# Attention's sums stored through memory in the output projection's layout, and expert results gathered into X

### Which function is being tuned?

```python
x = x + 0.5 * ffn(layernorm(x), wg, W, b)      # top-1 of 8 experts, capacity 512
x = x + attention(layernorm(x), Wq, Wkv, Wo)   # softmax with max, num / (den + 1e-8), then @ Wo.T
x = x + 0.5 * ffn(layernorm(x), wg, W, b)
...
e = jnp.exp(sim - m)
num = jnp.einsum('bhij,bhjd->bhid', e, v)
den = jnp.sum(e, axis=-1, keepdims=True) + eps
out = num / den
```

### What was edited?

Attention: the job "window" is gone. ScalarE adds the denominators' epsilon as a bias while it copies the sums to `osb`. SyncE stores `osb` into `AT`, which now has features on the partitions as the output projection wants its weights, and the denominators into a DRAM tensor. When a group's four windows are stored, the denominators are loaded 128 partitions wide, VectorE takes reciprocals, and they go to DRAM and come back broadcast over 16 rows per head; GpSimd multiplies `AT` by them, one pair of groups at a time. The output stage has no transposes, its weights are loaded during attention, and the last pair's chain of transfers runs in it. Expert layer: plain stores by slot into `Y` on SyncE's queue, and in the projection GpSimd gathers each tile of X from `Y` by its slots, with moments per block of 512 tokens instead of 1024.

```diff
+def store_window(sp, m, g, s, pair, w):
+    for h in range(GH):
+        sp.dma_start(m.AT[s * GF + h * DH:s * GF + (h + 1) * DH, ds(pair * SEQ + w * WIN, WIN)],
+                     m.osb[2 * DH * h:2 * DH * h + DH, :]).then_inc(m.osb_stored, 16)
+    sp.dma_start(m.DENS[ds(g, 1), :, w * WIN:(w + 1) * WIN].rearrange("g h t -> (g h) t"), m.osb[DH:P:2 * DH, :])\
+        .then_inc(m.osb_stored, 16)
...
+def load_recips(sp, m, pair, part):
+    half = SEQ // 2
+    for k in range(2 * GH):
+        sp.dma_start(m.rb[k * DH:(k + 1) * DH, :],
+                     m.RECIPS[ds(pair * 2 + k // GH, 1), k % GH:k % GH + 1, part * half:(part + 1) * half]
+                     .rearrange("g h t -> (g h) t").to_broadcast([DH, half])).then_inc(m.rb_in, 16)
+
+def normalise_window(nc, m, pair, w):
+    rows = m.AT[:, ds(pair * SEQ + w * WIN, WIN)]
+    return nc.gpsimd.tensor_tensor(rows, rows, m.rb[:, w % 2 * WIN:(w % 2 + 1) * WIN], ALU.mult)
...
-            def step(g, s, nxt, nb=None, nh=None):
+            def window_in(g, s, pair, w):
+                wait_alone(sp, o_out, raised(g, WINS, w + 1), passed)
+                store_window(sp, m, g, s, pair, w)
+
+            def step(g, s, nxt, pair, nb=None, nh=None):
+                if not first(g):
+                    window_in(g - 1, 1 - s, pair + (s - 1), WINS - 1)
+                    wait_alone(sp, m.osb_stored, per_group(g, OSB_DMAS * 16 * WINS), passed)
+                    load_dens(sp, m, g - 1)
+                window_in(g, s, pair, 0)
+                if not first(g):
+                    wait_alone(sp, m.rec_done, per_group(g, 1), passed)
+                    store_recips(sp, m, g - 1)
+                    wait_alone(sp, m.rec_stored, per_group(g, 16), passed)
+                    if s == 0:
+                        wait_alone(sp, m.norm_done, per_group(pair - 1, WINS, 1), passed)
+                        load_recips(sp, m, pair - 1, 0)
+                window_in(g, s, pair, 1)
+                if not first(g) and s == 0:
+                    wait_alone(sp, m.norm_done, per_group(pair - 1, WINS, 3), passed)
+                    load_recips(sp, m, pair - 1, 1)
                 max_rows_in(g, s, False)
+                window_in(g, s, pair, 2)
                 if nxt:
                     max_rows_in(g + 1, 1 - s, True)
                 if nb is not None:
                     sp.wait_ge(pv_done, raised(g, NU, NU))
                     load(nb, nh, s, g + 2)
...
-                if job is not None:
-                    act.wait_ge(job_ready, job)
-                nc.scalar.activation(osb[:, :], sums[:, :], ACT.Copy).then_inc(o_out, 1)
+                if w or not first(g):
+                    act.wait_ge(m.osb_stored, per_group(g, OSB_DMAS * 16 * WINS, OSB_DMAS * 16 * w))
+                nc.scalar.activation(osb[:, :], sums[:, :], ACT.Identity, bias=m.eps[:, 0:1]).then_inc(o_out, 1)
...
-        for w in range(-1, WINS - 1):
-            jobs[first_unit[w + 1] + 3].append(("window", w))
...
-            def window(at, g, number, w):
-                free(at, number)
-                pe.wait_ge(o_out, raised(g, WINS, w + 1))
-                for t in range(BT):
-                    last = pe.transpose(bank[number % RING][:, t * P:(t + 1) * P], osb[:, t * P:(t + 1) * P],
-                                        m.ident_f[:, :])
...
+            def gather(j):
+                for i in range(j * BT, (j + 1) * BT):
+                    nc.gpsimd.indirect_dma_start(
+                        out=m.X[:, i, 0:D], out_offset=None, in_=m.Y[:, :],
+                        in_offset=bass.IndirectOffsetOnAxis(ap=m.slot[:, i:i + 1], axis=0),
+                        bounds_check=TOKENS - 1, oob_is_err=False).then_inc(x_in[j], 16)
...
-            for r in range(ROUNDS):
-                sp.dma_start(m.X[:, r * TILES // ROUNDS:(r + 1) * TILES // ROUNDS, 0:D],
-                             m.SUM[r * per:(r + 1) * per, :].rearrange("(i p) d -> p i d", p=P)).then_inc(x_in[r], 16)
```

More of the change, by code:

```diff
@@ L75 @@
 EMPTY = 4
+OSB_DMAS = GH + 1
+RB_DMAS = 4 * GH
 FILLS = TILES // EMPTY
@@ L157, in _ @@
                                     base=WIN - P, pattern=[[-1, WIN]], channel_multiplier=1).then_inc(made, 1)
+            nc.gpsimd.affine_select(out=m.eps_by[:, :], in_=m.eps_by[:, :], compare_op=ALU.is_ge, fill=0.0, base=-DH,
+                                    pattern=[[-2 * DH, GH]], channel_multiplier=1).then_inc(eps_cut, 1)
+            pool.wait_ge(eps_cut, 1)
+            nc.gpsimd.affine_select(out=m.eps_by[:, :], in_=m.eps_by[:, :], compare_op=ALU.is_ge, fill=0.0,
+                                    base=2 * DH - 1, pattern=[[2 * DH, GH]], channel_multiplier=-1).then_inc(eps_cut, 1)
             for e in range(EXPERTS):
@@ L176, in __init__ @@
         self.rstd = m.X[:, :, RSTD] if in_rows else sb("rstd", [P, TILES])[:, :]
-        self.st_done, self.sum_done, self.step, self.var_done, self.rstd_done, self.shift_done = sems(
-            nc, stack, *(f"{tag}_{n}" for n in ("st_done", "sum_done", "mo_step", "var_done", "rstd_done", "shift_done")))
+        self.step, self.var_done, self.rstd_done = sems(
+            nc, stack, *(f"{tag}_{n}" for n in ("mo_step", "var_done", "rstd_done")))
+        if in_rows:
+            self.shift_done, = sems(nc, stack, f"{tag}_shift_done")
     def vector(self, dve, r):
@@ L289, in _ @@
                              xs[u0 * per:(u0 + k) * per, :].rearrange("(t p) d -> p t d", p=P)).then_inc(xe_in[n], 16)
+            if layer == 0:
+                for u in range(HALVES):
+                    sp.wait_ge(ye_ready, (u + 1) * HALF)
+                    sp.dma_start(m.Y[u * per:(u + 1) * per, :].rearrange("(t p) d -> p t d", p=P),
+                                 ye[:, u % YRING, :, :]).then_inc(added[u % YRING], 16)
+                for n in range(YRING):
+                    sp.wait_ge(added[n], HALVES // YRING * 16)
         @block.vector
@@ L403, in _ @@
                     scatter(r * RT + t)
-            pool.wait_ge(m.stored[layer], (16, 16 * BLOCKS)[layer])
+            if layer == 0:
+                return
+            pool.wait_ge(m.stored, 16 * BLOCKS)
             for u in range(HALVES):
@@ L605, in project @@
                                           "stored0", "stored1", "filled")))
-        x_in = sems(nc, st, *(f"pr_x_in{r}" for r in range(ROUNDS)))
+        x_in = sems(nc, st, *(f"pr_x_in{j}" for j in range(BLOCKS)))
         max_ready, max_read = sems(nc, st, "pr_max_ready", "pr_max_read")
@@ L653, in maxima @@
                     taken[0] += 1
[L655 to L660, removed]
+            for j in range(2):
+                dve.wait_ge(x_in[j], 16 * BT)
+                mo.vector(dve, j)
+                normalise(j)
             for j in range(BLOCKS):
@@ L663, in _ @@
                 maxima(after[j][0] - 1)
[L664 to L667, removed]
+                if j + 2 < BLOCKS:
+                    dve.wait_ge(x_in[j + 2], 16 * BT)
+                    mo.vector(dve, j + 2)
                 split(j, 0)
@@ L685, in third_parts @@
                         .then_inc(part3[n], 1)
-            for r in range(2):
-                mo.gpsimd(pool, r)
+            def gather(j):
[4 more added lines that the diff above has]
+                        bounds_check=TOKENS - 1, oob_is_err=False).then_inc(x_in[j], 16)
+            gather(0)
+            gather(1)
+            mo.gpsimd(pool, 0)
+            gather(2)
+            mo.gpsimd(pool, 1)
+            gather(3)
             fills = ([(m.part_max[0][:, :, :], NEG)] + [(m.K[s][ROWS:AROWS, :, :, :], 1.0) for s in range(2)]
@@ L692, in _ @@
             for j in range(BLOCKS):
+                if j + 2 < BLOCKS:
+                    mo.gpsimd(pool, j + 2)
                 third_parts(j)
+                if j + 4 < BLOCKS:
+                    gather(j + 4)
                 if j < len(fills):
@@ L793, in _, with load_dens, store_recips, attend @@
                 sp.wait_ge(stored[s], BLOCKS // 2 * dmas * 16)
-def attend(nc, m):
+def store_window(sp, m, g, s, pair, w):
[4 more added lines that the diff above has]
+        .then_inc(m.osb_stored, 16)
+def load_dens(sp, m, g):
+    sp.dma_start(m.dens[:, :], m.DENS[ds(g, 1), :, :].rearrange("g h (k x) -> (g h k) x", x=GH * SEQ // P))\
+        .then_inc(m.den_in, 16)
+def store_recips(sp, m, g):
+    sp.dma_start(m.RECIPS[ds(g, 1), :, :].rearrange("g h (k x) -> (g h k) x", x=GH * SEQ // P), m.recip[:, :])\
+        .then_inc(m.rec_stored, 16)
+def load_recips(sp, m, pair, part):
[7 more added lines that the diff above has]
+    return nc.gpsimd.tensor_tensor(rows, rows, m.rb[:, w % 2 * WIN:(w % 2 + 1) * WIN], ALU.mult)
+def attend(nc, m, io):
     with ExitStack() as st:
@@ L818, in attend @@
         (scores_ready, exp_done, pv_done, masked, job_ready, job_read, max_step, rows_ready, rows_stored, rows_early,
-         rows_late, o_out, norm_step, v_in, v_laid, passed) = sems(nc, st, *(f"at_{n}" for n in (
```

(150 more changed lines are left out.)

76 lines of the change are left out of this document (25 added, 51 removed).

### What does the profiler show before the change?

How to read it: one execution, slowest core, us unless ns; L and a number is a source line. 1 busy time by engine, 2 the same in 40 slices (tenths; PEclk the granted TensorE clock), 3 DMA queues, 4 the chain that set the end, 5 groups by cost and what they waited for, 6 DMA issues and landing times. The chain is left out here.

```text
span 1267.3 us, 37534 instructions
## 1 busy us (share of the span) xinstructions
PE 1064.0 (84%) x13912; PEld 539.1 (43%) x13912; DVE 918.0 (72%) x2491; ACT 706.8 (56%) x913; POOL 310.8 (25%) x447
## 2 busy tenths in 40 slices
PE   4455378887989999999899999899999999897374
PEld 2355244443433544544344444344454443384263
DVE  4434448878979999989799999889998992044343
ACT  4443022122656767767567766666776778845352
POOL 3747155222110210210211211111021021112745
PEclk9778689997989999999899999999999999998777
DMA  8853444433230210220120020021012000025252
GB/s 316 289 195 122 132 158 136 163 108 119 80 143 5 73 50 3 61 62 3 43 78 8 24 88 15 8 80 41 5 62 60 3 5 3 4 89 175 96 189 79
DMA packets 82202, 106.90 MB, mean 84 GB/s; under 512 B 23421, under 2 KB 69517, under 8 KB 81736
## 3 DMA queue, kind: packets, MB, share of 16 engines
q1 hardware_dynamic: 73744, 86.26, 21.0%
q0 software_dynamic: 6144, 16.28, 3.7%
q10 hardware_dynamic: 2128, 1.84, 0.5%
HBM read 54.01 MB, written 50.99 MB: 83 GB/s over the span
## 5 line engine op out<-in xcount | busy, mean ns | idle before, releaser
L996 ACT ACTIVATE at_e<-at_s 128x1024 f32<-128x1024 f32 (+3 forms) x640 | 541.0, 896 | 258.7 <-PE at_s L1192 252.3
L572 DVE TENSOR_REDUCE pm<-at_b 128x1 f32<-128x512 f32 x714 | 468.1, 685 | 50.4 <-PE at_b L561 49.2
L561 PE MATMUL at_b<-k,q 96*32 96x512 bf16 (+3 forms) x4704 | 387.2, 356 | 18.1 <-DVE pm L572 7.3
L1192 PE MATMUL at_s<-q,k 99*32 99x512 bf16 (+3 forms) x5120 | 353.5, 351 | 16.1 <-issue 7.1
L1155 PE MATMUL at_o<-at_e,v 128*32 128x512 f32 (+3 forms) x2560 | 300.5, 533 | 3.2 <-POOL at_e L969 2.9
L561 PEld LDWEIGHTS at_b<-k,q 96*32 96x32 bf16 x4704 | 129.9, 95 | 270.4 <-DVE pm L572 124.4
L573 DVE CUSTOM_DVE_ANT_0 at_junk<-at_b,maskneg 128x128 bf16<-128x128 f32 (+1 forms) x462 | 220.7, 485 | 20.4 <-PE at_b L561 17.1
L969 POOL TENSOR_SCALAR_AFFINE_SELECT at_e<-at_e 128x256 f32<-128x256 f32 x256 | 102.8, 409 | 516.8 <-ACT at_e L996 514.0
L1192 PEld LDWEIGHTS at_s<-q,k 99*32 99x32 bf16 x5120 | 133.9, 97 | 125.9 <-ACT at_e L996 31.1
L1155 PEld LDWEIGHTS at_o<-at_e,v 128*32 128x32 f32 x2560 | 82.2, 111 | 44.4 <-POOL at_e L969 6.6
L389 POOL DMA_INDIRECT slots<-X,f_slot x64 | 62.8, 982 | 45.4 <-DVE f_slot L346 18.5
(11 more groups left out here) (120 smaller groups left out, 862.7 us busy)
## 6 DMA issues: line engine op xcount, KB each, us to landing
slots<-empty SPq DMA_DIRECT2D x16, 520.0 KB, 8.8
f_xe<-slots SPq DMA_DIRECT2D x14, 520.0 KB, 8.5
q_parts<-pr_parts SPq DMA_DIRECT2D x8, 768.0 KB, 5.0
k_parts<-pr_parts SPq DMA_DIRECT2D x8, 768.0 KB, 3.9
q<-q_parts SPq DMA_DIRECT2D x32, 192.0 KB
k<-k_parts SPq DMA_DIRECT2D x32, 192.0 KB
sum<-X SPq DMA_DIRECT2D x1, 4096.0 KB, 18.1
f_we<-w_t SPq DMA_DIRECT2D x2, 2048.0 KB, 17.8
```

What stands on the lines that cost most here:

```text
L561: last = pe.matmul(bank[q:q + cols, 0:width], m.Q[s][0:ROWS, w, h, t % BT * P + q:t % BT * P + q + cols], m.K[s][0:ROWS, c, h, 0:width], s ...
L572: return nc.vector.tensor_reduce(out, bank[:, 0:width], AX.X, ALU.max)
L996: nc.scalar.activation(ex[n % ERING][:, 2 * half:2 * half + 2, off:WIN], score[half][:, :, off:WIN], ACT.Exp).then_inc(exp_done, 1)
L1192: last = pe.matmul(score[half][k:k + COLS, h, off:WIN], K[s][:, kb // BT, hh, key:key + COLS], Q[s][:, w, hh, off:WIN], start=True, stop=True)
```

### How long did it take before?

| what | us |
| --- | --- |
| median of 3 runs (lowest, highest) | 1267.57 (1264.58, 1268.35) |
| profiled execution, its own time | 1269.34 |
| its span | 1267.3 |
| busy: TensorE / VectorE / ScalarE / GpSimd | 1064.0 / 918.0 / 706.8 / 310.8 |
| last indirect scatter of the first expert layer starts | 123.58 |
| the four loads of `sum` into X start | 131.77 |
| first statistics of the projection start | 137.19 |
| last copy of attention's sums starts | 1104.85 |
| last residual addition of the output stage starts | 1146.35 |

### Did it help?

Slower: a run takes 20.9% more time than it did.

The kernel takes 1527.67 us with the change, against 1266.07 us for the kernel before on the same chip: ratio 1.2091, 95% interval 1.2048 to 1.2134. It is slower by 261.6 us, and 2.7 us above the upper end of the predicted range.

A forecast was written before the change was run, and what follows sets the result against it. Attention was taken to be paced by TensorE and VectorE side by side, with new ScalarE waits for stores: 1267.6 - 56 + 252 + 25 = about 1488, taken as 1480 us, 8 times in 10 between 1410 and 1525.

The forecast's parts named there:

- the mechanism: Attention's group starts: ScalarE waits for the last window's store behind 25 loads, about 42 us, six times: 252 us.
- The 25 us of the first group: Attention's first group: loads, zero fill and weights stand ahead of the first store, estimated at 25 us more.
- the 56 us of gain: Whole kernel: savings in attention (35 us), projection (about 9 us) and output stage (about 12 us), together 56 us.
- I count 35 us of that as gain: Attention: four transposes per window off TensorE and three VectorE operations removed, estimated to save 35 us.
- the projection's first statistics about 9 us earlier: Projection: gathering straight into X should bring its first statistics about 9 us earlier, counted as gain.
- output stage and catching up: Output stage without transposes loses about 12 us; VectorE and TensorE catch up a little, so 1480 instead of about 1488.
- The side that did not happen: SyncE's queue: stores pass the loads, only the gain remains, about 1212 us; chance of faster by over 0.3%: 0.05.

The follow-up runs named there:

- the kernel without waits: Changed kernel with four buffers of sums, VectorE's reciprocals at unit 25, GpSimd's products at units 31 and 35: 1236.65 us against 1262.06, ratio 0.9797.

### Why was the prediction right in direction and 48 us short?

- **The main cause.** The change made ScalarE wait for stores that stand behind bulk loads in one queue. The copy of attention's sums waited 288.1 us in the trace, and attention grew by 265.4 us. Left as late as they were, but with four buffers and the denominators asked for 17 units later, the same stores cost nothing that shows: that kernel takes 1236.65 us, 25 us less than the kernel before and 291 us less than the change. Its time and the 288.1 us of waits add up to 1524.8 us, 3 us from the measured 1527.67.
- **Right: the mechanism, and its size within 11 us.** The prediction said that ScalarE, which may overwrite the one buffer of sums only when the store has landed, stands about 42 us at each of six group starts, where 25 loads are ahead of that store, and 25 us in the first group: 277 us. Measured were 42.8 us each and 31.02 us, 288.1 us. The row to go by was a 12 KB transfer of the kernel before: it stood behind the same loads, was issued 37.6 us after the first of them (512.65 to 550.20; the prediction began with the second row of loads, at 514.61), and its issue alone took 12.77 us. The prediction called the end of that issue, 562.97, the landing; the transfer that waits for it is issued at 565.17, which would have made 44 us of the 42. The 25 us of the first group were an estimate with no row.
- **The step that failed: the 56 us of gain.** The sum took off 35 us for attention's saved work, 9 for an earlier projection and 12 for the output stage. The traces show 28.8 us (22.7 in attention apart from its waits, 3.1 lost ahead of it, 9.2 in the output stage). With 11 us more of waits and 8 us that were taken off for engines catching up, that is 46 of the 48 us between 1480 and 1527.67. The next three points take the terms one by one.
- **Wrong: "I count 35 us of that as gain".** Attention apart from its waits became 22.7 us shorter. The 22.9 us of VectorE's waiting that I took for a cost of every window were two waits, one of them 22.2 us long (us in total, times, longest):

```profile
DVE at_den L1060 <- PE at_b L1138: 22.9, 2, 22.2
```

  The long one stands before the last group's third window, where VectorE has no other job from 1057.6 to 1079.9 us and nothing is lost. Even 22.7 us is generous. In the trace of the kernel with the expert layer's half alone, whose attention is the old one, attention took 784.3 us and not 797.7; measured against that, 9.3 us were gained behind the waits, and 14.5 us in the kernel without waits (769.8 us). From the trace before to that of the kernel without waits, attention's busy time fell by 21.5 us on TensorE, which was busy 96% of it before, and by 20.2 us on VectorE, busy 84%. Which of the two shortened attention stays open: no run took the transposes or the VectorE operations away alone.
- **Wrong: "the projection's first statistics about 9 us earlier", taken as a gain of the whole.** The start did move, by 11.5 us (137.2 to 125.7), and attention nevertheless began 3.1 us later; with the expert layer's half alone the kernel took 1263.51 us against 1263.22. In the trace of that half the lead is still 9.5 us when ScalarE copies the fifth block's transposed tile (202.1 before, 192.6 there), 2.6 us one copy later, and at the eighth it is a lag of 4.5 us (256.2 before, 260.7 there). VectorE's rows there show extra work for most of these 14 us: a cast took 6.40 us where the longest before took 2.29, and the statistics of three blocks, which the kernel before had finished by 193.1 us, now stand among VectorE's other work from 196.95, 221.25 and 244.44, for 2.35, 3.5 and 2.35 us. TensorE's granted clock was 0.79, 0.84 and 0.93 in the three 20 us stretches from 190 to 250 us, where it was 1.00 before. No run moved these statistics or the cast alone.
- **Wrong in the small: output stage and catching up.** The stage became 9.2 us shorter where 12 were counted. The 8 us allowed for engines catching up after a wait had no row, and were not there: after one wait of 42.07 us, in which TensorE stood too, its granted clock was 0.50 (1.2 GHz) from 632 to 637 us, against 1.00 (2.4 GHz) from 585 to 590, ahead of the wait.
- **The side that did not happen.** Had the stores passed the loads, only the gains would have remained, at 1212 us as I put it. With the waits gone the kernel takes 1236.65 us: the gains were 25 us, not 56.

### What carries over to other kernels?

Before a small transfer is put into a queue that also carries bulk loads, find in the trace a small transfer already standing behind those loads, and take its landing for that of the new one; here this gave 42 us for waits of 41.4 to 44.4. If an engine waits for it, either give it a buffer so that nobody waits, and follow the next consumer down the chain, since with buffers alone the wait moved to VectorE (222.7 us); or move it to another queue and count the issuing engine's time (59.4 us of ScalarE's here), and what waits for that engine. A wait that a row sums up over a stage may be one long wait at the stage's end: look at its count and its longest before it goes into a sum.

### What did the hardware show that I had not expected?

- **A store on a second queue landed beside the loads of the first.** With the stores on ScalarE's queue a window's five transfers had landed at most 13.0 us after the sums were in the buffer (522.6 to 535.6) while SyncE's loads ran; in SyncE's queue, behind the loads, it took 48.6 us from the sums in the buffer to the copy that waited (584.1 to 632.8), 32.2 of them before the first issue. The Trainium skill, "DMA: Bandwidth & Descriptors", section "Queues, rings and completion order", says that each DMA engine takes turns between the queues it has work for, packet by packet, and takes descriptors of one queue's ring in order. The two measured times fit both statements; no trace here shows the packets themselves.
- **Issuing transfers stopped ScalarE.** Five issues took 4.0 us out of ScalarE each time (59.4 us in fifteen), and the kernel with them was 80 us slower than the one that left the stores late and let nobody wait. In the traces of the two, attention differs by 73 us (842.4 and 769.8, first to last scores): TensorE's waits for ScalarE's exponentials differ by 50 us, and its busy time, for the same matmuls, by 27 us. TensorE's granted clock was 1.00 (2.4 GHz) from 500 to 521 us; then TensorE stood 3.4 us for ScalarE, until 527.5, and from 527 to 533 us the clock was 0.50, its lower level (1.2 GHz), with eight score matmuls of 512 columns taking 1.07 us where they had taken 0.61.
- **A cast on VectorE ended with a fill on GpSimd, in three traces.** In the kernel after, one of VectorE's casts took 6.42 us where the median of sixteen is 0.69 us, and it ends 0.55 us after a fill of GpSimd's that had started 1.05 us before it:

```profile
199.85 6.42 DVE L657 CAST pr_parts<-pr_rest 128x1024 bf16<-128x1024 f32 x1
```

```profile
198.80 6.92 POOL L726 MEMSET k<- 3x8192 bf16 x1
```

  In the kernel before, the longest of these casts took 2.29 us (209.54 to 211.83), and it too ends 0.54 us after a fill of 6.92 us that started at 204.37; so the collision was there already and grew by 4.1 us. With the expert layer's half alone the cast took 6.40 us and ended 0.55 us after the fill. The Trainium skill, "SBUF — State Buffer", section "Who interferes with whom", says that a cast in one of VectorE's two-port modes and a GpSimd instruction exclude each other for the whole instruction, and that the later one waits; 6.42 us agrees: the fill's last 5.87 us and 0.55 us more, about the 0.69 us of an undisturbed cast. No run here moved the fill to test it.
